# A graph neural network with experts on one core: one-hots built eight to an instruction, 25 edge buckets, 16-bit counts

**Profiler page.** One profiled execution on the slowest core, in us unless ns is written; L12 is line 12 of the kernel. 1 busy time (PEld: TensorE's weight loads), 2 busy tenths in 40 slices (PEclk: granted clock), 3 DMA queues, 4 the chain that ended last, 5 costly groups with the idle time before them and its releaser, 6 DMA issues. The chain is left out here.

```text
span 2519.1 us, 52519 instructions
## 1 busy us (share of the span) xinstructions
PE 2215.0 (88%) x19967; PEld 1538.7 (61%) x19967; DVE 1792.9 (71%) x3720; ACT 1295.7 (51%) x1873; POOL 842.4 (33%) x495
## 2 busy tenths in 40 slices
PE   5667399999989999989999989999936999999995
PEld 2222167776467776467776457776423777777773
DVE  9999865557855557855557865557874777887774
ACT  7541466663256663256664256664212666666662
POOL 1010164444564445564445554445313000000003
PEclk9878599999999999999999999999955999999997
DMA  8100100001010001010001000001035777777775
GB/s 291 47 11 1 34 14 13 12 10 35 20 29 10 3 21 34 14 34 3 10 22 34 13 23 13 12 21 35 1 92 174 228 227 224 226 223 226 226 231 166
DMA packets 225801, 193.22 MB, mean 77 GB/s; under 512 B 16348, under 2 KB 180758, under 8 KB 225620
## 3 DMA queue, kind: packets, MB, share of 16 engines
q1 hardware_dynamic: 222420, 180.53, 23.3%
q0 software_dynamic: 3200, 10.24, 1.3%
HBM read 156.01 MB, written 25.70 MB: 72 GB/s over the span
## 5 line engine op out<-in xcount | busy, mean ns | idle before, releaser
L842 POOL TENSOR_TENSOR gnn_work<-gnn_work 128x1250 f16<-128x1250 f32 x160 | 409.5, 2569 | 469.6 <-ACT gnn_work L1149 469.6
L100 PE MATMUL moe_bank<-moe_rowsT,moe_w_gu 128*128 128x256 f16 x3264 | 366.8, 274 | 4.5 <-issue 3.1
L977 DVE CUSTOM_DVE_ANT_0 gnn_work<-gnn_psum,log_count 128x1250 f32<-128x1250 f32 x160 | 233.6, 1460 | 180.5 <-PE gnn_psum L100 171.7
L100 PEld LDWEIGHTS moe_bank<-moe_rowsT,moe_w_gu 128*128 128x128 f16 x3264 | 318.5, 98 | 51.0 <-issue 7.2
L100 PE MATMUL gnn_psum<-gnn_qk 128*128 128x512 f16 (+1 forms) x1440 | 280.1, 340 | 20.2 <-DVE gnn_best L977 16.1
L1141 ACT ACTIVATE gnn_work<-gnn_work,gnn_shift 128x1250 f32<-128x1250 f32 x160 | 213.4, 1334 | 160.0 <-DVE gnn_shift L980 160.0
L100 PE MATMUL gnn_psum<-gnn_v,gnn_pT 128*128 128x128 f16 x4800 | 292.1, 219 | 0.0
L100 PEld LDWEIGHTS gnn_psum<-gnn_v,gnn_pT 128*128 128x128 f16 x4800 | 274.4, 98 | 0.0
L100 PE MATMUL gnn_psum<-gnn_yT,gnn_w_qkv 128*128 128x512 f16 (+1 forms) x1152 | 215.1, 347 | 8.1 <-issue 8.1
L100 PE MATMUL gnn_psum<-gnn_w_o,gnn_work 128*128 128x512 f16 x960 | 215.7, 379 | 3.5 <-DVE gnn_work L1087 3.5
L100 PEld LDWEIGHTS gnn_psum<-gnn_qk 128*128 128x128 f16 x1440 | 132.5, 98 | 140.0 <-DVE gnn_best L977 21.6
(11 more groups left out here) (274 smaller groups left out, 3648.8 us busy)
## 6 DMA issues: line engine op xcount, KB each, us to landing
moe_raw<-in_L_ffn_gate_up_proj SPq DMA_DIRECT2D x272, 256.0 KB, 3.2
moe_raw<-in_L_ffn_down_proj SPq DMA_DIRECT2D x68, 512.0 KB, 4.4
slot_rows_in<-zero_rows SPq DMA_DIRECT2D x17, 512.0 KB, 11.9
moe_rows<-slot_rows_in SPq DMA_DIRECT2D x17, 512.0 KB, 5.3
slot_rows_out<-moe_o_rows SPq DMA_DIRECT2D x34, 256.0 KB, 4.3
gnn_raw<-in_L_gnn_m_w SPq DMA_DIRECT2D x8, 1024.0 KB, 5.2
log_count<-zero_rows SPq DMA_DIRECT2D x12, 512.0 KB, 14.8
gnn_raw<-in_L_gnn_wq SPq DMA_DIRECT2D x16, 256.0 KB, 2.9
```

The source lines that it names most:

```text
L100: ins = pe.matmul(out, stationary(a, k), moving(b, k), start=k == 0 and i == 0, stop=k == n_k - 1 and i == len(PASSES) - 1)
L842: pool.tensor_tensor(parts[:, t % NP, 1, 0:NODES], probs[:, t % NP, 0:NODES], parts[:, t % NP, 0, 0:NODES], ALU.subtract).then_inc(S["e_lo ...
L977: dve.tensor_tensor_reduce(probs[:, t % NP, 0:NODES], scores, log_count[:, t, :], 1.0, 2 * MASKED, ALU.add, ALU.max, slot).then_inc(S["bes ...
```

**Old kernel.**

| what | us |
|---|---|
| median of 3 runs | 2521.0 |
| lowest and highest | 2518.21, 2522.77 |
| profiled execution, its own time | 2520.87 |
| span of its trace | 2519.1 |

**Computes.**

```python
src = jax.random.randint(jax.random.fold_in(_gk, 2), (20000,), 0, 1250, jnp.int32)
dst = jnp.minimum((1250 * jax.random.uniform(jax.random.fold_in(_gk, 3), (20000,)) ** 2.0).astype(jnp.int32), 9999)
_o = jnp.argsort(dst, stable=True)
src = src[_o]
dst = dst[_o]
...
scores = jnp.einsum('ehd,ehd->eh', q[src], k[dst])
smax = jax.ops.segment_max(scores, src, num_segments=N)
ex = jnp.exp(scores - smax[src])
denom = jax.ops.segment_sum(ex, src, num_segments=N)
attn = ex / denom[src]
out = jax.ops.segment_sum(attn[:, :, None] * v[dst], src, num_segments=N)
```

**Patch.** The destinations are cut into five parts of 250, which gives 25 buckets, and groups of four chunks: 64 groups, 256 chunks. Eight one-hots are made by one VectorE instruction that compares two 16-bit tensors: `spread`, which holds each column number four times in a row, and the values of eight edge columns or chunks, read with a repeat over the width. The tables of one-hots therefore lie with the chunk index (four) innermost, and TensorE and ScalarE read or write them with a step of four elements. The sort works in 20 blocks of eight columns, every second one scaled by ScalarE, the others by VectorE. Each group of counts is copied out of PSUM by one ScalarE instruction as 16-bit floats without packing, and one VectorE instruction adds it to 16-bit counts; four buffers for it take the place of two. The additions stand two pairs of groups behind the one-hots. The sum over the buckets that gives an edge its position is made by halving additions in place of one reduction. The counts lie in the upper half of `log_count`, and some buffers share memory.

```diff
-FIELD = 4096
-FIELD_W = -(-DST_HALF // 2)
-HOT_W = FIELD_W + 1
-BUCKETS = 2 * SRC_SETS
-CHUNKS_IN_GROUP = 8
+DST_PARTS = 5
+DST_W = NODES // DST_PARTS
+BUCKETS = SRC_SETS * DST_PARTS
+CHUNKS_IN_GROUP = 4
 GROUP = CHUNKS_IN_GROUP * P
 GROUPS = (EDGES - BUCKETS) // GROUP + BUCKETS
 SORTED = GROUPS * CHUNKS_IN_GROUP
+SET = 4
+PAIRS = GROUPS // 2
 SORT_BLK = 8
-assert GROUP < FIELD and ECOLS % SORT_BLK == 0 and DST_HALF * 2 == NODES
+assert ECOLS % SORT_BLK == 0 and CHUNKS_IN_GROUP == SET and SORT_BLK == 2 * SET and GROUPS % 2 == 0 and DST_PARTS * DST_W == NODES and SORTED <= 512
...
-        bank = [ctx.enter_context(nc.psum_tensor(f"pre_bank{i}", [P, 512], F32)) for i in range(8)]
+        bank = [ctx.enter_context(nc.psum_tensor(f"pre_bank{i}", [P, 512], F32)) for i in range(4)]
+        pair_psum = ctx.enter_context(nc.psum_tensor("pre_pair", [P, 4, 512], F32))
+        bank = bank[0:2] + [pair_psum[:, i, :] for i in range(4)] + bank[2:4]
         sorted_bank, before_bank, total_bank = bank[0:2], bank[2], bank[3]
-        pair_bank = [bank[2:4], bank[4:6]]
+        pair_bank = [pair_psum[:, 2 * a:2 * a + 2, :] for a in range(2)]
...
-        rank = sb("edge_rank", [EP, BUCKETS, ECOLS])
+        same_room = sb("same_bucket", [P, BUCKETS * ECOLS], F16)
+        same_bucket = same_room[0:EP, :].rearrange("p (b j) -> p b j", b=BUCKETS)
+        rank_room = sb("edge_rank", [P, BUCKETS * ECOLS])
+        rank = rank_room[0:EP, :].rearrange("p (b j) -> p b j", b=BUCKETS)
...
-        block_step = sb("block_step", [1, GROUPS, BUCKETS])
-        reached = sb("reached", [1, GROUPS, BUCKETS])
-        block_sum = sb("block_sum", [1, GROUPS])
-        block_of = sb("block_of", [1, GROUPS], I32)
-        columns = sb("columns", [P, PAD], F16)
-        place_hot = sb("place_hot", [EP, 2 * SORT_BLK, P], F16)
-        place_src = sb("place_src", [EP, 2 * SORT_BLK, P], F16)
-        place_dst = sb("place_dst", [EP, 2 * SORT_BLK, P], F16)
-        chunk_hot = sb("chunk_hot", [EP, 2 * SORT_BLK, SORTED], F16)
-        sorted_src = sb("sorted_src", [P, SORTED])
-        sorted_field = sb("sorted_field", [P, SORTED])
-        sorted_dst = sb("sorted_dst", [P, SORTED])
-        sorted_weight = sb("sorted_weight", [P, SORTED])
-        src_hot = sb("src_hot", [P, 2 * CHUNKS_IN_GROUP, SRC_W], F16)
-        dst_hot = sb("dst_hot", [P, 2 * CHUNKS_IN_GROUP, HOT_W], F16)
-        packed = sb("packed", [P, 2, 2, HOT_W], I32)
+        chunk_i, place_i = src_set, src_low
+        own = sb("own", [EP, 2, ECOLS])
+        block_step = sb("block_step", [GROUPS, BUCKETS])
+        reached = sb("reached", [GROUPS, BUCKETS])
+        block_sum = sb("block_sum", [GROUPS, 1])
+        block_of = sb("block_of", [GROUPS, 1], I32)
+        spread = sb("spread", [P, SRC_W + 1, SET], F16)
+        group_number = sb("group_number", [GROUPS, 1])
+        place16 = sb("place16", [EP, ECOLS], F16)
+        chunk16 = sb("chunk16", [EP, ECOLS], F16)
+        src16 = sb("src16", [EP, ECOLS], F16)
+        dst16 = sb("dst16", [EP, ECOLS], F16)
+        place_hot = sb("place_hot", [EP, 2, 2, P, SET], F16)
+        place_src = sb("place_src", [EP, 2, 2, P, SET], F16)
+        place_dst = sb("place_dst", [EP, 2, 2, P, SET], F16)
+        chunk_hot = sb("chunk_hot", [EP, 2, 2, SORTED, SET], F16)
+        sorted_src = sb("sorted_src", [P, SORTED], F16)
+        sorted_dst = sb("sorted_dst", [P, SORTED], F16)
+        src_hot = sb("src_hot", [P, 2, 2, SRC_W, SET], F16)
+        dst_hot = sb("dst_hot", [P, 2, 2, DST_W, SET], F16)
+        packed = sb("packed", [P, 4, 2, DST_W], F16)
         at_least_1 = sb("at_least_1", [P, 2, NODES])
-        logs = sb("logs", [P, 2, NODES])
+        logs = rank_room[:, 0:2 * NODES].rearrange("p (i n) -> p i n", i=2)
...
-        counts = log_count[:]
-        count_blocks = counts.rearrange("p t (h n) -> p (t h) n", h=2)
-        fields = packed[:].rearrange("p a i n -> p (a i n)").bitcast(U16).rearrange(
-            "p (a i n c) -> p a i n c", a=2, i=2, c=2)
+        log_flat = log_count[:].rearrange("p t n -> p (t n)")
+        counts_room = log_flat[:, TILES * NODES // 2:]
+        counts = counts_room.bitcast(U16).rearrange("p (t n) -> p t n", t=TILES)
+        count_blocks = counts.rearrange("p t (h n) -> p (t h) n", h=DST_PARTS)
+        last_mask = same_room[:].bitcast(F32)[:, 0:NODES]
...
+        def on_act(n):
+            return n % 2 == 1
...
-            step(dve.tensor_scalar(dst_half[:], edges[:, 1, :], float(DST_HALF), None, ALU.is_ge), 1)
-            dve.scalar_tensor_tensor(bucket[:], src_set[:], 2.0, dst_half[:], ALU.mult, ALU.add)
+            for q in range(1, DST_PARTS):
+                ins = dve.tensor_scalar(past[:, q - 1, :], edges[:, 1, :], float(q * DST_W), None, ALU.is_ge)
+            step(ins, 1)
+            dve.tensor_tensor(past[:, 0:2, :], past[:, 0:2, :], past[:, 2:4, :], ALU.add).then_inc(edge_step, 1)
+            dve.wait_ge(edge_step, 2)
+            step(dve.tensor_tensor(dst_part[:], past[:, 0, :], past[:, 1, :], ALU.add), 3)
+            dve.scalar_tensor_tensor(bucket[:], src_set[:], float(DST_PARTS), dst_part[:], ALU.mult, ALU.add)
             dve.tensor_scalar(src_in[:], src_low[:], 1.0, None, ALU.add)
-            step(dve.scalar_tensor_tensor(dst_in[:], dst_half[:], -float(DST_HALF), edges[:, 1, :], ALU.mult,
-                                          ALU.add), 2)
+            step(dve.scalar_tensor_tensor(dst_in[:], dst_part[:], -float(DST_W), edges[:, 1, :], ALU.mult,
+                                          ALU.add), 4)
             for b in range(BUCKETS):
                 ins = dve.tensor_scalar(in_bucket[:, b, :], bucket[:], float(b), None, ALU.is_equal)
-            step(ins, 3)
+            step(ins, 5)
             dve.wait_ge(sort_const, 6)
-            step(dve.tensor_tensor_scan(rank[:].rearrange("p b j -> p (b j)"),
-                                        same_bucket[:].rearrange("p b j -> p (b j)"),
-                                        in_bucket[:].rearrange("p b j -> p (b j)"), 0.0, ALU.mult, ALU.add), 4)
+            step(dve.tensor_tensor_scan(rank.rearrange("p b j -> p (b j)"),
...
+                                        same_bucket.rearrange("p b j -> p (b j)"),
+                                        in_bucket[:].rearrange("p b j -> p (b j)"), 0.0, ALU.mult, ALU.add), 6)
             dve.tensor_copy(row_total[:], rank[:, :, ECOLS - 1]).then_inc(totals_ready, 1)
...
             for b in range(BUCKETS):
                 ins = dve.scalar_tensor_tensor(rank[:, b, :], rank[:, b, :], offset[:, b:b + 1], in_bucket[:, b, :],
                                                ALU.add, ALU.mult)
-            step(ins, 11)
-            step(dve.tensor_reduce(chunk[:], rank[:].rearrange("p b j -> p j b"), AX.X, ALU.add), 12)
-            step(dve.tensor_copy(position[:], chunk[:]), 13)
+            step(ins, 13)
+            half = BUCKETS // 2
+            at = 14
+            while half >= 3:
+                step(dve.tensor_tensor(rank[:, 0:half, :], rank[:, 0:half, :], rank[:, half:2 * half, :], ALU.add), at)
+                half, at = half // 2, at + 1
+            dve.tensor_tensor(own[:, 0], rank[:, 0, :], rank[:, 1, :], ALU.add)
+            step(dve.tensor_tensor(own[:, 1], rank[:, 2, :], rank[:, BUCKETS - 1, :], ALU.add), at)
+            step(dve.tensor_tensor(position[:], own[:, 0], own[:, 1], ALU.add), at + 1)
             dve.tensor_scalar(chunk_i[:], position[:], P.bit_length() - 1, None, ALU.arith_shift_right)
-            step(dve.tensor_scalar(place_i[:], position[:], P - 1, None, ALU.bitwise_and), 14)
-            dve.tensor_copy(chunk[:], chunk_i[:])
-            step(dve.tensor_copy(place[:], place_i[:]), 15)
+            step(dve.tensor_scalar(place_i[:], position[:], P - 1, None, ALU.bitwise_and), at + 2)
+            dve.tensor_copy(chunk16[:], chunk_i[:])
+            dve.tensor_copy(src16[:], src_in[:])
+            dve.tensor_copy(dst16[:], dst_in[:])
+            step(dve.tensor_copy(place16[:], place_i[:]), at + 3)
+
+            def spread_over(values, n, width):
+                return values[:, n * SORT_BLK:(n + 1) * SORT_BLK].rearrange("p (g u) -> p g u", u=SET).unsqueeze(2
+                                                                          ).to_broadcast([EP, 2, width, SET])
 
             dve.wait_ge(columns_ready, 2)
-            for j in range(ECOLS):
-                slot = j % (2 * SORT_BLK)
-                if j % SORT_BLK == 0 and j >= 2 * SORT_BLK:
-                    dve.wait_ge(place_free, j // SORT_BLK - 1)
-                if on_act(j):
-                    dve.tensor_scalar(place_hot[:, slot, :], columns[0:EP, 0:P], place[:, j:j + 1], None, ALU.is_equal)
-                else:
-                    dve.tensor_scalar(place_src[:, slot, :], columns[0:EP, 0:P], place[:, j:j + 1],
-                                      src_in[:, j:j + 1], ALU.is_equal, ALU.mult)
```

(228 more changed lines are left out.)

35 lines of the change are left out of this document (11 added, 24 removed).

**Estimate beforehand.** VectorE was taken to bound the preparing stage, with ScalarE also full in the sort. Ranking +16, sort -15, counting -40 and logarithm +4 sum to -35 us, giving 2486 us, range 2466 to 2520.

**Outcome.** The edit cost 0.51% of the run time.

The changed kernel takes 2532.86 us (median of 5 runs, 2531.88 to 2536.73), against 2520.9 us before: a ratio of 1.0051, with a 95% interval of 1.0037 to 1.0066. It is slower by 12 us, where 35 us less was forecast. The span of its trace is 2531.1 us.

What follows compares the result with a forecast made beforehand.

Steps and rivals of the forecast that it cites:

- VectorE to bound the counting: Preparing stage: VectorE was taken as the bound, without idle time in counting, and full together with ScalarE in the sort.
- the comparison: One-hots on VectorE: comparing two 16-bit tensors over 2048 elements, which had no row, was put at about 1.15 us.
- The sort: Preparing stage: the sort was to fall from 72 us to some 56, counted as -15 us.
- ten pairs of blocks: Sort: room frees only after a ScalarE block of 16 scalings (4.6 us), so ten pairs at 5.5 us give some 56.
- The way to a slower kernel: Rival: comparison at one element at a time, 2.2 us; sort about 90, counting about 190, time about 2580 us; slower 0.12.
- Ranking: Before the sort: scan grows from 3.49 to 8.7 us, other bucket work by some 11 us, together +16 us.
- Counting: Preparing stage: 32 pairs at about 3.5 us, 112, plus 16 for other work: 128 us against 168, or -40.
- The register read and the addition: Counting on VectorE: each of a pair's two additions, including the register read, was put at 0.4 to 0.7 us.
- The 4 us added for the logarithm: Logarithm stage: otherwise left as it was, with 4 us more for its tighter order.

**Why the prediction was wrong.**

It had one failed step that turned the sign, two terms of the wrong size, and several that held.

**TensorE's side of the new layout was given no price.** The prediction took VectorE to bound the counting, and VectorE with ScalarE the sort, after the change as before it. It priced what the layout by fours does for VectorE, and not what it does to the engine that reads the tables with a step of four elements. That is the main cause of the outcome. A matmul over 256 columns comes every 0.23 us with the step of 8 bytes, at full granted clock, and the kernel before had one over 232 contiguous columns every 0.10 us. With the moving operand alone made contiguous (other elements of the same tables, the work the same in size) the changed kernel took 2491.8 us in place of 2532.9, a ratio of 0.9893 (0.9876 to 0.9909) to the kernel before; with only the weights contiguous it took 2531.7. TensorE filled the sort (73 of 76 us) and, with its drains, the counting, where a pair of groups of four chunks took 4.50 us instead of the 3.22 us that VectorE needs. The matmul at the new step was a price as uncertain as that of the comparison, and it should have had a term and a rival. At 0.23 us the 320 matmuls of the sort are 74 us, more than the 66.9 us that the sort took without the step. The 512 of the counting are 118 us, which alone is less than the 126.3 us that the counting took without the step; with the drains, some 0.41 us for each of 64 groups (2.25 us from group to group less eight times 0.23), they are an estimated 144 us, which is more.

The Trainium skill, in "SBUF — State Buffer", Specifications, gives SBUF lines of 16 bytes that want at least two accesses each for full bandwidth. By that rule a step of 8 bytes, which touches each line twice, would be free. The runs show otherwise for the moving operand at a granted clock of 1.00: 0.23 us at 8 bytes, 0.115 at 4 bytes and 0.11 contiguous. The measurement decides.

**The drain of TensorE was left out.** At each group's end TensorE waits until its last matmul is done before it frees the one-hots, and the change has 64 groups in place of 29. With VectorE waiting for the finished group directly, and the step kept, the kernel took 2508.6 us, 24 us less. The two costs overlap: with the step gone too, VectorE sets the pace, and what the drain would still cost was not run.

**The clock and the step work together in the counting.** The granted clock (the share of TensorE's full speed that was allowed) of the counting averaged 0.69 in the changed kernel, between the levels of 1.2 and 2.4 GHz (0.50 and 1.00). A higher clock alone bought nothing: without the drain it averaged 0.90 and a matmul still came every 0.23 us. But at 0.50 the step costs little: eight matmuls over 250 columns take 1.95 us with it and 1.83 us without, against 1.02 us without it at 1.00. With the moving operand contiguous the clock of the counting averaged 0.89, so the 32 us gained there are not the step's alone. Had the clock stayed at 0.50, a pair of groups would take about 4.26 us in place of 4.50, an estimate from these rows (1.83 us and a gap of 0.30, twice), and 32 pairs would gain some 8 us. What raised the clock stays open. In the sort the clock averaged 1.00 with the step and 0.95 without, and the 10 us there are the step's.

**The sort was sized too short even without the step.** Forecast was 56 us; with a contiguous moving operand it took 66.9 us, and 64.9 with both operands contiguous. The one bound that was named, ten pairs of blocks (one scaled by VectorE, one by ScalarE) at 5.5 us, comes to 6.2 to 6.4 us a pair in these traces. ScalarE's scalings started every 0.30 us, 4.8 us a block instead of 4.6; how the rest divides between the places where engines wait for each other was not separated.

**What held.** The comparison of 2048 16-bit pairs was put at 1.15 us, below the two nearest rows of 1.28 and 2.28 us; it starts every 1.13 us and lasts 1.22. The way to a slower kernel that the prediction named, one element at a time, did not occur; the kernel became slower by one that it did not name. The Trainium skill, "VectorE: DVE Perf Modes", Side-by-side, has 1224 ns for 2048 bf16 elements at two a cycle; the trace agrees with 1.22 us for 16-bit floats. Ranking was forecast at +16 us and took +15.5: the scan grew from 3.49 to 8.49 us, the 25 offsets take 7.48 us. That is one trace; in three of the five traces of its variants a small copy in the ranking took 4.43 us in place of 0.19, beside two writes of GpSimd, and the ranking was about 3.5 us longer. Counting was forecast at 128 us and takes 126.3 with the moving operand contiguous, at the higher clock that came with it. The register read and the addition cost 0.4 to 0.7 us as forecast (0.64 us from start to start). The 4 us added for the logarithm did not come: that stage has the same length in both kernels.

In sum, with the moving operand contiguous, the counting is 43 us shorter than in the kernel before (169.2 to 126.3) and the sort about 5, for 15 to 19 us more of ranking. With the step the changed kernel loses 32 us of that in the counting (158.5 against 126.3, drain and clock included) and 10 in the sort (77.1 against 66.9), and ends slower than it began.

**What to carry to other kernels.**

When a layout is changed to suit one engine, price the same tile at every engine that reads it: here the order that lets VectorE take two 16-bit elements at once made each matmul cost double. Read a matmul's price from the distance between starts at a known granted clock, and compare it per column with that of a contiguous one at the same clock; if it is above, look at the step of the moving operand. Do it where the granted clock is 1.00, for at 0.50 the step hardly showed (1.95 against 1.83 us for eight matmuls). And where groups are made smaller, count the fixed gap behind each one: 64 drains in place of 29 were worth up to 24 us in a kernel whose TensorE had become the bound.

**What the hardware showed that was not expected.**

- The moving operand of a 16-bit matmul: 0.23 us over 256 columns (0.90 ns a column) with a step of 8 bytes at a granted clock of 1.00; 0.11 us contiguous and 0.115 us with a step of 4 bytes at the same clock.
- With the step of 8 bytes the pace does not follow the granted clock: over 250 columns a matmul came every 0.23 us at 1.00 (38 in 8.72 us) and every 0.22 to 0.23 us at 0.50 (eight in 1.95 us). Contiguous, eight took 1.02 us at 1.00 and 1.83 us at 0.50.
- The same step of 8 bytes in the weights left a weight load at 116 to 117 ns while the moving operand had the step too, and made it 118 to 126 ns instead of 102 to 103 ns while the moving operand was contiguous. It changed no kernel time beyond the spread; in the traces the sort was 1 to 2 us shorter without it.
- A VectorE copy of 25 elements took 4.43 us in three traces in which GpSimd wrote two buffers at the same time, and 0.19 us in the other three traces of the new layout. That the two are cause and effect was not tested.
- ScalarE writing 128 elements with a step of 8 bytes shows 562 ns against 396 ns contiguous, yet starts an instruction every 0.30 us both ways.
